# Six static gather slots per destination and a list of 240 columns, in place of eight and 168

### What is the reference?

```python
x_i, x_j = x[dst], x[src]
feat = jnp.concatenate([x_i, x_j - x_i], axis=-1)
msg = feat @ W.T + b                                  # [206250, 128]
out = jax.ops.segment_max(msg, dst, num_segments=6250)
out = jnp.where(jnp.isfinite(out), out, 0.0)
y = layernorm(x + out, axis=-1)
```

### Which lines change?

`SLOTS` goes from 8 to 6 and `LIST` from 21 x 8 = 168 to 40 x 6 = 240. The static blocks issue 300 gathers instead of 400, the list 240 instead of 168, the ends 50 as before, 590 instead of 618 in all. There are 99 blocks instead of 78 (31 static, 40 list, 5 static, 9 ends, 14 static). `BLOCK_TIME` goes from 4.9 to 3.7 pairs. The tree of maxima in `fold_static` is written for six rows. A history write is 384 KB instead of 512 KB.

```diff
--- before.py
+++ after.py
@@ -48,10 +48,10 @@
     PIECES = [(0, 8), (8, 24), (24, LO)]
     WIDE = max(l1 - l0 for l0, l1 in PIECES)
 
-    SLOTS = 8
+    SLOTS = 6
     REST = 20
     REST_AT = KEYS - SLOTS - REST
-    LIST = 21 * SLOTS
+    LIST = 40 * SLOTS
     REST_BITS = 10
     assert LO * REST < 1 << REST_BITS
     RING = 4
@@ -72,7 +72,7 @@
     CODES = HI + 1
     PAIRS = LO // 2
     TURN_AT = (40, 43, 46)
-    BLOCK_TIME = 4.9
+    BLOCK_TIME = 3.7
     CHUNK_GROUPS = [0, 2, 5, 8, 11, GROUPS]
     CHUNKS = len(CHUNK_GROUPS) - 1
     CHUNK_LO = [min(g * GROUP, LO) for g in CHUNK_GROUPS]
@@ -1100,15 +1100,13 @@
             def fold_static(k):
                 lo = static_lo(k)
                 r = rows[k % RING][0:HI, :, :]
-                n = SLOTS // 2
-                while n > 1:
-                    chain(dve.tensor_tensor(r[:, 0:n, :], r[:, 0:n, :], r[:, n:2 * n, :], ALU.max))
-                    n //= 2
+                chain(dve.tensor_tensor(r[:, 0:3, :], r[:, 0:3, :], r[:, 3:6, :], ALU.max))
+                chain(dve.tensor_tensor(r[:, 0, :], r[:, 0, :], r[:, 1, :], ALU.max))
                 if has_rows[lo]:
-                    chain(dve.tensor_tensor(r[:, 0, :], r[:, 0, :], r[:, 1, :], ALU.max))
+                    chain(dve.tensor_tensor(r[:, 0, :], r[:, 0, :], r[:, 2, :], ALU.max))
                     ins = dve.tensor_tensor(M[0:HI, lo, :], M[0:HI, lo, :], r[:, 0, :], ALU.max)
                 else:
-                    ins = dve.tensor_tensor(M[0:HI, lo, :], r[:, 0, :], r[:, 1, :], ALU.max)
+                    ins = dve.tensor_tensor(M[0:HI, lo, :], r[:, 0, :], r[:, 2, :], ALU.max)
                 has_rows[lo] = True
                 ins.then_inc(s_folded, 1)
```

### What does the profiler show before the change?

The page is one execution under the profiler, slowest core; times in us unless marked ns, Lnnn a source line. Parts: engine busy times, 40 slices in busy tenths (PEclk is TensorE's granted clock), DMA queues, the critical chain, the costliest instruction groups (busy, mean ns, idle before and its releaser), DMA issues.

```text
span 1047.3 us, 11622 instructions
## 1 busy us (share of the span) xinstructions
PE 708.7 (68%) x3117; PEld 343.9 (33%) x3117; DVE 827.1 (79%) x1459; ACT 530.7 (51%) x862; POOL 693.1 (66%) x695
## 2 busy tenths in 40 slices
PE   4487488874778767657898888887678999710000
PEld 4454244332334333233343434343233434500000
DVE  7787669998999999999877777875667777568564
ACT  2752266752655545435575656655346677612212
POOL 3477477617777787775677666765446777777773
PEclk9755589996999989999999999999789999955555
DMA  8632221101121111111113223799984224933222
GB/s 232 179 76 70 66 51 48 44 3 46 48 48 48 46 43 44 40 39 31 44 51 91 85 86 104 82 61 75 73 84 117 53 52 105 207 86 93 82 72 61
DMA packets 35973, 77.65 MB, mean 74 GB/s; under 512 B 12321, under 2 KB 19680, under 8 KB 35518
## 3 DMA queue, kind: packets, MB, share of 16 engines
q0 software_dynamic: 21520, 42.33, 25.5%
q1 hardware_dynamic: 14387, 34.55, 10.9%
HBM read 55.71 MB, written 21.94 MB: 74 GB/s over the span
## 4 chain that ended last, share of the span: by engine, by line
DVE 18%; PE 15%; POOL 14%; issue 9%; DMA 7%; ACT 1%; DVEq 0%; ACTq 0%; POOLq 0%
POOL mid L503 14%; PE p_pair L757 11%; DVE mid L1178 6%; DMA history<-mid 5%; DVE mid L1124 5%; PE p_dot L743 3%; DMA mid<-history,end_idx 2%; DVE mid L1105 1%; DVE mid L1025 1%; DVE mid L1023 1%; PE p_turn L731 1%; DVE mid L1027 1%; DVE mid L1022 1%; DVE order L1066 0%; ACT mid L623 0%
## 5 line engine op out<-in xcount | busy, mean ns | idle before, releaser
L757 PE MATMUL p_pair<-mid,parts_sb 126*128 126x500 bf16 (+1 forms) x1950 | 524.9, 380 | 146.5 <-DVE mid L1178 136.9
L623 ACT ACTIVATE mid<-p_dot,code_bias 126x500 bf16<-126x500 f32 (+1 forms) x650 | 428.5, 662 | 338.3 <-PE p_dot L743 337.6
L503 POOL DMA_INDIRECT mid<-table,stage x400 | 420.2, 1051 | 193.8 <-issue 114.9
L1178 DVE TENSOR_TENSOR mid<-mid,p_pair 128x1000 f32<-128x1000 f32 (+1 forms) x312 | 360.2, 1155 | 112.5 <-PE p_pair L757 93.6
L757 PEld LDWEIGHTS p_pair<-mid,parts_sb 126*128 126x128 bf16 x1950 | 159.9, 100 | 412.6 <-ACT mid L623 205.3
L743 PE MATMUL p_dot<-mid,code_w 126*126 126x500 bf16 (+3 forms) x650 | 246.6, 380 | 0.0
L503 POOL DMA_INDIRECT mid<-table,list_key x168 | 160.1, 953 | 86.8 <-issue 46.3
L743 PEld LDWEIGHTS p_dot<-mid,code_w 126*126 126x126 bf16 (+1 forms) x650 | 91.9, 142 | 69.1 <-issue 8.1
L1105 DVE TENSOR_TENSOR mid<-mid 125x512 f32<-125x512 f32 x100 | 55.7, 557 | 41.1 <-DMA mid<-table,stage 39.2
L490 POOL DMA_INDIRECT keys_sb<-keys_dram,pos_i x50 | 51.8, 1036 | 32.5 <-DVE pos_i L894 17.7
L1124 DVE SCALAR_TENSOR_TENSOR mid<-mid,cap 128x128 f32<-128x128 f32 x168 | 59.1, 352 | 15.2 <-DMA history<-mid 9.9
(11 more groups left out here) (188 smaller groups left out, 474.0 us busy)
## 6 DMA issues: line engine op xcount, KB each, us to landing
history<-mid SPq DMA_DIRECT2D x21, 512.0 KB, 3.8
mid<-table,stage POOLq DMA_INDIRECT x400, 2.6
big<-in_x_dram SPq DMA_DIRECT2D x1, 2800.0 KB
big<-own SPq DMA_DIRECT2D x1, 2800.0 KB
mid<-table,list_key POOLq DMA_INDIRECT x168, 3.0
out_dram<-M SPq DMA_DIRECT2D x12, 224.0 KB
big<-in_x_dram SPq DMA_DIRECT2D x3, 672.0 KB
table<-M SPq DMA_DIRECT2D x3, 672.0 KB
```

Source lines behind the costliest of these rows:

```text
L503: pool.indirect_dma_start(out=rows[k % RING][:, u, :], out_offset=None, in_=source, in_offset=bass.IndirectOffsetOnAxis(ap=index, axis=0)) ...
L623: act.activation(hot[n % 4][0:CODES, 0:w], p_dot[n % 2][0:CODES, 0:w], ACT.Relu, bias=code_bias[0:CODES, 0:1]).then_inc(s_hot, 1)
L757: mm = pe.matmul(p_pair[pair % 2][:, t % 2, 0:w], parts[m][0:CODES, LO - 1 - t, :], hot[n % 4][0:CODES, 0:w], start=(m == 0), stop=(m == 2))
L1178: dve.tensor_tensor(a, a, p_pair[pair % 2][:, :, 0:w], ALU.max).then_inc(s_maxed, 1)
```

### What were the times without the change?

| | before |
|---|---|
| median time | 1046.17 us |
| profiled execution: own time / span | 1049.03 us / 1047.3 us |
| mean granted TensorE clock | 0.855 |
| PE busy | 708.7 us (68%), 3117 matmuls |
| DVE busy | 827.1 us (79%) |
| ACT busy | 530.7 us (51%) |
| POOL busy | 693.1 us (66%) |
| software DMA queue | 21520 packets, 42.33 MB, 25.5% of 16 engines |
| hardware DMA queue | 14387 packets, 34.55 MB, 10.9% |
| chain that ended last | DVE 18%, PE 15%, POOL 14%, issue 9%, DMA 7% |

### What did the forecast say?

GpSimd issuing one gather after another was taken to set the end after about 814 us. From 1046 us, 36 saved in the tail, 11 and 12 given back: 1033 us, range 1012 to 1055.

### What happened to the run time?

New time over old: 1.0253, so slower.

The changed kernel takes 1072.62 us (median of two runs, 1072.52 to 1072.73) against 1046.17 us: a ratio of 1.0253 (95% interval 1.0209 to 1.0297), slower by 26.5 us. The profiled execution took 1072.73 us, its span is 1071.0 us.

The account below looks back on a forecast made before the run.

Parts of the forecast that it names:

- only two things give time back: Against the 36 us tail saving: ends due later (11 us) and list steps costing VectorE more (12 us), nothing else.
- the saving in the tail: From the ends on, GpSimd issues 134 gathers instead of 162; 28 x 1.28 = 36 us leave the path.
- the landing time of a write shrinks with the smaller block: List history writes: latency comes with the number of outstanding gathers, so nothing changes per column; taken as the likeliest.
- The strongest rival of the forecast: Late list blocks: fixed write latency, VectorE waits about 5 us in ten blocks, 1083 us; slower by over 2% given 0.10.
- The two terms of 11 and 12 us: Ends due at pair 273 instead of 267, 11 us; VectorE's list work holds up pairs, matrix work ends 12 us later.
- the forecast had 0.35: Static folds on VectorE: each of 36 drops about 0.35 us of tree work, 13 us against 25 us of list steps.
- the forecast pace: Ends and last static blocks: GpSimd issues one gather after another, 1.28 us apart.

### Why was the prediction wrong?

The forecast was 1033 us (1012 to 1055), a gain of 13 us; the kernel took 1072.62 us, a loss of 26.5 us. The forecast summed three terms: 36 us saved by 28 fewer gathers in the tail, 11 us lost because the ends are due six pairs later, 12 us lost because 72 more list steps cost VectorE more than the smaller static folds save. The step that failed is the claim that only two things give time back, some 23 us together: it puts at nothing the wait that the denser fold schedule causes early in the kernel, which the runs showed to be worth 17.8 us. A second step was mis-sized, the saving in the tail (24.2 us, not 36). The first gather of the ends, which opens the tail, moved from 825.7 to 873.6 us in the profiled executions, 47.9 us later.

**The main cause is a wait at 232 to 254 us that the forecast did not look for.** The new fold schedule of 3.7 pairs per block makes block 8 due at pair 37, but the second piece of keys is ordered only at pair 45. VectorE then catches up on three blocks whose gathers GpSimd has just started, and stands idle for 18.2 us. TensorE's next transposition comes 18.3 us later than before (268.5 for 250.2 us), and as VectorE is busy for 98.6 us of the 100 after 300 us, nothing absorbs the delay. With those folds alone made due later, the wait vanished and the kernel took 1.0083 of the time before in place of 1.0253, 17.8 us less (12 to 23). This is two thirds of the measured loss. The forecast applied the schedule (block k due at pair 3.7k + 7) only late in the kernel, where it gave the six pairs, and not where keys and gathers start.

By the traces this wait and the shorter saving are all that the forecast lacked. In the profiled execution with the folds made due later the first ends gather comes at 848.4 us, 22.7 us after the old kernel's, as forecast (23); the wait adds 25.2 us to that, and 22.7 + 25.2 - 24.2 is the 23.7 us between the two spans. That agreement is in part luck: the execution was 4.7 us faster than the median of its kernel, and the 22.7 us contain a loss that the forecast had put at nothing, the next one.

**The second cause is that the late list stage costs the new kernel more.** Most partitions have no list entry left in the last columns and read one common row of the table. In the changed kernel the DMA engines are then busy 0.99 at 71 GB/s and history writes land after 19.8 us (median); with the empty places spread over many rows they land after 2.3 us. Spreading them took 26.4 us (1.0253 to 1.0001) from the new kernel and only 9.9 us from the old one (to 0.9905), a difference of some 16 us.

The forecast took it as likeliest that the landing time of a write shrinks with the smaller block and that nothing changes per column. Both came out: the median was 26.0 us for the six writes of 512 KB from 700 to 790 us in the old kernel and 18.1 us for the nine of 384 KB from 740 to 840 us in the new one, and with the common row a column took 1.9 us in either kernel. What does not follow is that nothing is lost. Without the common row the old kernel took 1.5 us for a column in that stretch and the new one 1.3 us, so the same slow pace took 13.6 us from the old kernel in five blocks and 27.9 us from the new one in eight. The strongest rival of the forecast, a fixed delay with 5 us lost in each of ten blocks and 1083 us, was nearer in time, by luck: the delay was not fixed, and VectorE waited in the open 19.0 us in seven waits (9.9 us in four before), not 50. Letting VectorE run one history write further ahead, with a third buffer, took off 9 us (3 to 15), about one write, while writes went on at one in 11.9 us (11.3 with two buffers). That the stage is limited by the pace of the DMA engines, and not by how long VectorE waits for a buffer, is shown by this run and by the spread rows. Why many reads of one row are so slow is not shown.

**The two terms of 11 and 12 us were, if anything, too large.** With both causes taken out of both kernels as far as they have them, the first ends gather comes at 825.3 us in the new and at 811.3 us in the old kernel: 14.0 us, where the forecast had 23. The 47.9 us are then 14.0, plus 18.5 for the early wait, plus the 29.8 us that the common row costs the new kernel less the 14.4 us that it costs the old one, each read from where that gather starts in the single traces. One part of the 12 us went the other way: a smaller static fold saves 0.27 us (two maxima of 0.557 us on average became one of 0.553 and one of 0.29 us), where the forecast had 0.35. VectorE's extra work before the ends was thus about 16 us (72 steps of 0.352 us less 36 folds at 0.27 us).

**The saving in the tail was over-sized: 24.2 us, not 36.** GpSimd does issue at the forecast pace (the 50 ends gathers from 873.6 to 936.5 us, 1.28 us apart). But a four-block ring now holds 24 gathers, 30 us, in place of 32, 40 us. While the load of x runs, one ends gather is in flight for 25.8 us, and this time GpSimd runs out of free blocks and idles 8.6 us; before, where a gather was in flight for 19.0 us beside the same load, it idled 0.3 us. These 8.3 us are most of the 11.8 us that are missing; the rest was not followed up. Starting the load after the ends changed nothing (ratio 1.0240): VectorE then waited 15.3 us for the load. So it is not shown that a better place for the load would give the missing part back.

Taken together the forecast's idea, fewer gathers in a tail that GpSimd bounds, is sound and was outweighed: with both added losses removed the new kernel takes 0.9758 of the time before. That is less than the old kernel takes with the same cure of its list places, by 15.4 us by the ratios and by 10.4 us by the plain medians, which come from two chips. The Trainium skill (Perfetto Trace Analysis, section DMA Instruction, SWDGE) says that a gather's interval ends when its descriptors are written and not when the data has moved. The traces agree: from 750 to 800 us GpSimd's gathers have a median of 944 ns with the common row and with the rows spread alike, so the time for which GpSimd is busy with a gather, which makes up most of the 1.28 us that the forecast took as its price, could not show the slow stage; landing times, the DMA share and GpSimd's waits for a free block (16.0 us of these 50 us, against 4.3) could.

### What carries over to other kernels?

When a block gets smaller and a schedule denser, check every place where the schedule's line crosses the time at which its inputs are ready: here VectorE was told to fold blocks whose gathers had only just been started, and paid 18.2 us of their latency in the open. Padding of a gather should not point at one row, which cost 9.9 us in one kernel and 26.4 us in the other; a stage with a high DMA share at few GB/s was the sign of it. Where a shared resource slows a stage, compare the pace that it allows with the pace that each kernel would have without it (1.9 us a column in both, against 1.5 and 1.3 us here), not only one latency with another.

### What did the runs show of the hardware?

- Indirect gathers in which nearly every partition reads the same 512-byte row load the DMA engines far more than gathers of different rows: share 0.99 at 71 GB/s against 0.32 at 97 GB/s, 28 gathers issued in 50 us against 38. Other transfers suffer with them; history writes landed after 19.8 us in place of 2.3.
- Under that load the landing time of a write grew with the number in flight, 19.8 us for two and 30.5 us for three, at nearly the same rate (one every 11.3 and 11.9 us). Gathers and writes together went at 1.9 us for each gather, with six or with eight of them to a write. The Trainium skill (DMA: Bandwidth & Descriptors, section Anatomy of one DMA) states a fixed cost of about 2 us for a transfer issued by GpSimd. The shortest landing of a 64 KB gather before the change was 2.4 us, which fits; the 28.8 us of the longest does not come from that cost.
